# A graph network of four stages on one core: changed graph attentions, and an expert stage that takes the shared network, the gathers and the scatters in between its matmuls

### What is the reference?

```
alpha = leaky_relu(qi + kj, 0.2)
m = segment_max(alpha, dst);  e = exp(alpha - m[dst]);  z = segment_sum(e, dst)
a = e / (z[dst] + EPS)
out = segment_sum(a * oj, dst)
```

```
scores = sigmoid(x @ gate.T);  topk_score, topk_ids = top_k(scores.T, capacity)
xg = x[topk_ids]
out = (silu(xg @ Wg.T) * (xg @ Wu.T)) @ Wd.T * topk_score
y = zeros.at[topk_ids].add(out)
shared = (silu(x @ Ws_g.T) * (x @ Ws_u.T)) @ Ws_d.T
return y + shared
```

### What was edited?

**Attention.** (a) `edge_logits` gives q and k as rows with one group of six matmuls (weights `logit_w`, 2 x heads columns), right after the projection and ahead of `to_tokens`; `logit_columns` turns q into columns with four small transposes. (b) The counts enter as logarithms: `log_counts` makes mask + ln(max(count, 1)) in place of `cnt`, and `edge_max` adds that; the exp then gives the counted weight, and its sum comes as `accum_out` of ScalarE's exp. The multiplication in `edge_weights` is gone. (c) Weights are transposed as they are, which waits for the exp only, and the division by the sum comes after the aggregation: `inverse_row` multiplies ones by the diagonals to get the inverses as a row, ScalarE copies it, and VectorE multiplies. (d) In the last attention two heads are aggregated into one bank, in halves. A diagonal buffer may be written again when the row made of it is copied out.

**Experts.** The hardware loop is written out. Each pair has 18 units of two tiles, and single steps of other work stand after each: one of the 144 matmuls of the shared network's up part (banks 4 and 5), the next pair's place, gather (bank 6), the scatter of three chunks of this pair and three of the last one (bank 7), in which the shared network's down part for one or two chunks of its hidden features is summed as well. VectorE adds bank 7 straight to `XT`. Shared weights come in 36 tiles of 384 KB through a ring of eight, issued by GpSimd. The output goes in six transfers.

```diff
+        z_row = area(F_ + 8, 2, N)
+        shared_ring = area(E_, SRING, D)
+            for m in range(KC):
+                sp.wait_ge(dve_done.sem, dve_done.at(("experts_x", NPAIR - 1, m)))
+                sp.dma_start(io["out"][:, m, :], XT[:, m, :]).then_inc(out_done, 16)
...
+            for n, (c, kind) in enumerate(shared_tiles):
...
+                if kind < 2:
+                    pool.dma_start(to, io["weights"][SHARED_UP + 2 * c + kind, :, 0:D]).then_inc(shared_in[n % SRING], 16)
+                else:
+                    rows = io["weights"][SHARED_DOWN + c // KC:SHARED_DOWN + 2 * KC:2, :, c % KC * P:(c % KC + 1) * P]
...
             def weights_transposed(tag, h, r, buf):
 
-                pe.wait_ge(dve_done.sem, dve_done.at((tag, "diag", h)))
+                pe.wait_ge(act_done.sem, act_done.at((tag, "exp", h, r, NT - 1)))
...
+            def inverse_row(tag, h):
+
+                out = open_bank()
+                pe.wait_ge(dve_done.sem, dve_done.at((tag, "diag", h)))
+                for t in range(NT):
+                    ins = mm(out[:, t * P:(t + 1) * P], ones[:, :], diag[h % 2][:, t, :], last=t == NT - 1)
...
                     linear((tag, "xr", r), KC, tiles, source, ready if r == 0 else None)
+                    edge_logits(tag, heads, r, xr, after(bank_free, (tag, "xr", r)))
                     if r < relations - 1:
-                        to_tokens((tag, "xr_tok", r), xr, after(bank_free, (tag, "xr", r)))
-                    edge_logits(tag, heads, r, xr, after(bank_free, (tag, "xr", r)), q, k)
+                        to_tokens((tag, "xr_tok", r), xr)
+                    logit_columns(tag, heads, r)
...
+                to_tokens("x_rows", XN)
...
+                for n in range(SHARED_FIRST):
+                    shared_up(n // (2 * KC), n // KC % 2, n % KC)
...
                 for p in range(NPAIR):
+                    pe.wait_ge(act_done.sem, act_done.at(("x_gather", p, 1)))
+                    for u in range(UNITS):
+                        if u < 2 * FB:
+                            up_unit(p, u // 2, ("x_gate", "x_up")[u % 2])
+                            if u and u % 2 == 0:
+                                hidden_rows(p, u // 2 - 1)
+                        else:
...
+                            down_unit(p, half, j, out)
+                            if u == 2 * FB:
+                                last_hidden_rows(p)
+                        if shared_step(p, u):
+                            shared_up(*shared_step(p, u))
+                        if p and u < 3:
+                            scatter(p - 1, 3 + u)
+                        if p + 1 < NPAIR and u == 3:
+                            gather_place(p + 1)
+                        elif p + 1 < NPAIR and 4 <= u < 4 + KC:
+                            gather(p + 1, u - 4)
+                        if u >= UNITS - 3:
+                            scatter(p, u - (UNITS - 3))
...
+            def log_counts(relations):
+
+                for r in range(relations):
+                    act.wait_ge(dve_done.sem, dve_done.at(("at_least_one", relations, r)))
+                    nc.scalar.activation(cnt[r], cnt[r], ACT.Ln).then_inc(act_done.sem, act_done.tick(("log_count", relations, r)))
...
                 dve.wait_ge(dve_done.sem, dve_done.now())
                 if h >= 2:
 
-                    dve.wait_ge(bank_free.sem, bank_free.at((tag, "weights_t", h - 2, relations - 1, NT - 1)))
+                    dve.wait_ge(bank_free.sem, bank_free.at((tag, "z", (h - 2) // 2 if tag == "gat" else h - 2)))
```

More of the change, by code:

```diff
@@ new lines, in up_unit @@
+                def up_unit(p, b, kind):
+                    out = open_bank()
+                    slots = [take_x_tile(p, tiles) for e in range(2)]
+                    for k in range(KC):
+                        for e, rows in enumerate(half_rows):
+                            ins = mm(out[rows, :], x_pair[p % 2][:, k, rows], x_ring[:, slots[e], k * 512:(k + 1) * 512],
+                                     k == 0, k == KC - 1, k == KC - 1)
+                            if k == KC - 1 and e == 0:
+                                ins.then_inc(x_tile_free.sem, x_tile_free.tick())
+                    state["pending"] = x_tile_free
+                    ins.then_inc(bank_full.sem, bank_full.tick((kind, p, b)))
@@ L975, in _ @@
+                for m in range(3, KC):
+                    scatter(NPAIR - 1, m)
             norm_sums("ln6", XT, after(dve_done, "moe2_x"))
@@ L1431, in graph_attention @@
                 to_tokens("ft_rows", tokens(A_))
-                linear("res", KC, of(chunks(C_)))
+                for m in range(1, KC):
+                    res(m)
                 exps(0)
@@ new lines, in scatter, with places @@
+                def scatter(p, m):
+                    dve.wait_ge(agg_done.sem, agg_done.at(("experts", p, m)))
+                    v.tensor_tensor(XT[:, m, :], XT[:, m, :], bank[7][:, :], ALU.add).then_inc(
+                            dve_done.sem, dve_done.tick(("experts_x", p, m)))
+                def places(p):
+                    slots = place[p % 2].rearrange("p t (e s) -> p t e s", e=2)
+                    one = slot_iota[:, :].rearrange("p (a b s) -> p a b s", a=1, b=1)
+                    v.tensor_tensor(slots, one.to_broadcast([P, NT, 2, CAP]),
+                                         slot_of[:, :, 2 * p:2 * p + 2].rearrange("p t (e a) -> p t e a", a=1).to_broadcast([P, NT, 2, CAP]),
+                                         ALU.is_equal).then_inc(dve_done.sem, dve_done.tick(("x_place", p)))
```

590 lines of the change are left out of this document (334 added, 256 removed).

### What does the profiler show before the change?

How to read it: one execution, slowest core, us unless ns; L and a number is a source line. 1 busy time by engine, 2 the same in 40 slices (tenths; PEclk the granted TensorE clock), 3 DMA queues, 4 the chain that set the end, 5 groups by cost and what they waited for, 6 DMA issues and landing times.

```text
span 5279.4 us, 41695 instructions
## 1 busy us (share of the span) xinstructions
PE 4878.1 (92%) x16012; PEld 2327.2 (44%) x16030; DVE 1026.3 (19%) x1998; ACT 1011.0 (19%) x1736; POOL 29.6 (1%) x55
## 2 busy tenths in 40 slices
PE   8999999999999999988999999998899988888887
PEld 6444444444445545444444444444534433333333
DVE  3771111213101316012200000102721000000000
ACT  0121112232103326122201010102511111111111
POOL 0000000000000000000000000000000000000000
PEclk9999999999999999999999999898999999999999
DMA  2012222121231110103111212231034399999998
GB/s 111 1 68 81 69 69 76 58 66 48 89 95 56 52 60 1 56 20 104 56 60 59 75 44 90 77 100 52 9 104 150 147 409 412 413 408 413 413 417 369
DMA packets 111651, 720.40 MB, mean 136 GB/s; under 512 B 13120, under 2 KB 13312, under 8 KB 72624
## 3 DMA queue, kind: packets, MB, share of 16 engines
q1 hardware_dynamic: 107568, 689.09, 34.8%
q10 hardware_dynamic: 2016, 18.49, 0.9%
q0 software_dynamic: 1952, 11.18, 0.6%
HBM read 711.90 MB, written 6.82 MB: 136 GB/s over the span
## 4 chain that ended last, share of the span: by engine, by line
PE 81%; DMA 11%; DVE 4%; ACT 2%; issue 1%; SPq 0%; ACTq 0%; DVEq 0%
PE bank L353 75%; DMA mem<-in_experts 11%; PE bank L507 3%; PE bank L474 2%; PE bank L351 1%; DVE rstd L1556 1%; DVE mem L1813 1%; ACT mem L1266 0%; DVE mem L1795 0%; ACT mem L1000 0%; DVE mem L1791 0%; DMA mem<-in_edges 0%; DVE mem L1559 0%; ACT mem L1142 0%; DVE mem L1553 0%
## 5 line engine op out<-in xcount | busy, mean ns | idle before, releaser
L353 PE MATMUL bank<-mem 128*128 128x512 f32 (+6 forms) x11616 | 3953.2, 569 | 241.5 <-DMA mem<-in_experts 126.8
L353 PEld LDWEIGHTS bank<-mem 128*128 128x128 f32 (+3 forms) x11616 | 1721.6, 173 | 2434.5 <-issue 2306.6
L1000 ACT ACTIVATE mem<-bank,cols 128x512 f32<-128x512 f32 (+1 forms) x139 | 95.8, 689 | 976.2 <-PE bank L353 976.2
L1000 ACT ACTIVATE mem<-bank 128x512 f32<-128x512 f32 x174 | 104.0, 598 | 579.6 <-PE bank L353 563.8
L507 PE MATMUL bank<-mem 128*128 128x512 bf16 x798 | 177.8, 382 | 1.2 <-DVE mem L1642 0.3
L2037 DVE TENSOR_TENSOR mem<-mem,EV 128x512 f32<-128x512 f32 x48 | 33.2, 692 | 669.4 <-ACT EV L1512 669.4
L1566 DVE TENSOR_TENSOR mem<-mem,EV 128x512 f32<-128x512 f32 x48 | 33.2, 693 | 642.0 <-ACT EV L1011 642.0
L353 PE MATMUL bank<-mem,ones 128*128 128x512 f32 (+1 forms) x232 | 109.8, 646 | 25.8 <-ACT mem L1034 17.4
L507 PEld LDWEIGHTS bank<-mem 128*128 128x128 bf16 x816 | 79.9, 98 | 99.2 <-issue 3.8
L1791 DVE SCALAR_TENSOR_TENSOR mem<-mem 128x2048 f32<-128x2048 f32 x27 | 61.8, 2290 | 300.2 <-ACT mem L1266 300.1
L474 PE MATMUL bank<-mem 128*128 (+1 forms) x544 | 117.9, 379 | 1.2 <-ACT rstd L1037 0.8
(11 more groups left out here) (287 smaller groups left out, 2301.4 us busy)
## 6 DMA issues: line engine op xcount, KB each, us to landing
mem<-in_experts SPq DMA_DIRECT2D x282, 1536.0 KB, 12.8
mem<-in_weights SPq DMA_DIRECT2D x462, 512.0 KB, 3.6
mem<-in_experts ACTq DMA_DIRECT2D x6, 1536.0 KB, 14.7
mem<-in_feats ACTq DMA_DIRECT2D x3, 2048.0 KB, 22.1
scratch<-mem POOLq DMA_DIRECT2D x5, 1024.0 KB, 4.9
mem<-scratch POOLq DMA_DIRECT2D x5, 1024.0 KB, 7.2
mem<-in_feats ACTq DMA_DIRECT2D x1, 2560.0 KB, 34.9
mem<-in_xT SPq DMA_DIRECT2D x1, 1536.0 KB, 6.7
```

The source lines that it names most:

```text
L353: ins = nc.tensor.matmul(out, lhsT, rhs, start=start, stop=stop)
L1000: nc.scalar.activation(dst(m), src[0:width, :], func, scale=scale, **how).then_inc(bank_free.sem, bank_free.tick((label, m)))
```

### How long did it take before?

| | |
|---|---|
| median of 3 runs | 5286.51 us (5283.1 to 5288.95) |
| the profiled execution | 5281.22 us |
| its span, first to last instruction | 5279.4 us, 41695 instructions |
| busy in the span | PE 4878.1 (92%), PEld 2327.2 (44%), DVE 1026.3 (19%), ACT 1011.0 (19%), POOL 29.6 (1%) |
| read from HBM, written | 711.90 MB, 6.82 MB |
| mean granted TensorE clock | 0.968 |

### What happened to the run time?

Change in run time: -4.1%.

The kernel with the change takes 5069.5 us (median of 4 runs, 5063.2 to 5071.1); the kernel before took 5285.2 us beside it. The ratio is 0.9588, 95% interval 0.9573 to 0.9602. Forecast was 5056 us, in a range from 5025 to 5105. The profiled execution took 5071.1 us, its span is 5069.0; the sum of the prediction, laid on the span of before, gives 5049.3 for it. The 20 us between them are a shortfall of 27.5 in one stage and a surplus of 7.8 in the others.

A forecast was written before the change was run, and what follows sets the result against it. TensorE's queue was taken to bound up to about 4180 us, the expert-tile stream after. Terms -191.8, -50.3, +1 and +11 sum to -230.1: 5051.1 from the profiled 5281.2, 5056 as median, range 5025 to 5105.

The forecast's parts named there:

- Part 1, start: Expert stage: shared network leaves TensorE's path, so the first unit starts at about 3993.4 us instead of 4179.8.
- Part 1, stream: Expert tiles: 453.7 MB at 426.5 GB/s in 1063.8 us, plus 4 us for imperfect interleaving; all of Part 1 -191.8 us.
- Part 1, tail: End of the expert stage, from the last unit: about 18.6 us against 18.9 before, so no gain.
- Part 2: Logits of the six relations: 18.7, 17.1 and 16.6 us become 9.6, 9.6 and 8.0, twice; -50.3 us.
- Part 3: Softmax of the two relational attentions: savings and new serial steps sum to +1 us, bounds -12 and +15.
- Part 4: Last graph attention: VectorE waits for a pair's z to be copied out before new diagonals; +11 us, bounds -14 and +20.
- The rule that short idles make the clock swing: Copy phases of the first relational attention would also run at 1.2 GHz: 8 us more than the sum.
- B: Rival: TensorE bounds the expert stream, each insertion costing 0.3 us extra, 147 us per pair; 5116 us, chance 0.15.
- C: Rival: the new wait in the last attention doesn't bind, 8.6 us a head; 5031 us, chance 0.12.
- D: Rival: the shared network is not hidden in the expert stage, only the dips go; 5217 us, chance 0.05.
- E: Rival: slower than before, as the written-out pair loop waits for 38 instruction packets, 5540 us if in full; chance 0.05.

The follow-up runs named there:

- even order: Against the change: the shared network's 18 matmuls per pair moved out of units 15 to 17 and 0 to 2 into units 3 to 14; 5056.8 us.
- run without the shared bytes: Even order, most shared up and gate matmuls and all down matmuls left out, 28 of 36 shared tiles replaced by 8 KB transfers; 5025.4 us.
- early row: Against the change: last attention's row of inverse sums made and copied right behind the pair's transposes, ahead of the next head's exps; 5051.3 us.

### Why was the prediction right, and where it was off?

**What bounds the kernel.** Right. The two regimes are there: TensorE's order in the attentions, where taken-out work came off in full (logits -52.8 against -50.3), and the stream behind them, where 13 us less of TensorE's work a pair gave no more than the same work in even order (5057.5 against 5056.8). But the stream bounds it only just: TensorE's work is as long as the stream's, as the next part says.

**Part 1, start.** Right to 1.1 us: the first unit starts at 3948.43, 29.9 behind x_logit.

**Part 1, stream.** The term that failed, by 26.5 us; two steps of it did not hold. The first is "It keeps up by 3%". The prediction added up 133.4 us of TensorE's work for a pair; the even order shows 139.2 and 134.4 in turns, 136.8 in the mean, where the stream was reckoned at 136.9. The slack of 3.5 us a pair was not there, and in pairs with two down chunks TensorE needs more than the stream. (Of the terms, the gather was taken at 5.6 us and takes 6.4: a unit with a sixth of it 6.44, without 5.37. The rest was not taken apart.)

The second is "a lag of 6 us, and the ring holds 22 us". The lag was about right: 8.6 us a unit, as the long border has it (51.8 over six), but against 7.4 and not 7.6 a unit, 7.5 us. The 22 us were wrong. The ring has six tiles of 3.7 us each, but TensorE holds two while it works, so the transfers stand still once the other four have landed: 14.8 us, and from that goes the unit of 5.4 to 9 us in which nothing is freed. Some 6 to 9 us remain. The trace shows the ring running dry in that way: ahead of the long border an expert tile finds three or four others under way when it is issued and lands 12 to 17 us later; those issued at 4371.86 and 4380.79 find one, and land in 7.2 and 7.0. And the units with the gather, 6.44 us and one shared matmul of 0.86, take 7.3 against 7.4, so they give no time to catch up. The sign "slices at 426 without dips" did not come for that reason.

The even order shows the size: **15.6 us** of the 26.5. Laying out the runs of 512 bytes gave another **3.3** (1086.2 to 1082.9). The Trainium skill, DMA: Bandwidth & Descriptors, Why small descriptors are slow, gave an estimate of 2; the measurement, with ranges that just overlap, agrees in size; their whole cost may be larger, since TensorE holds the long pairs there. The remaining **7.6** and the margin of 4, which was meant for imperfect interleaving, are 11.6 us over the bare sum; in the run without the shared bytes 11.0 us are left as well. That run locates most of it: over 3990 to 4950 us its expert tiles come at 406.54 MB in 960 us, 423.5 GB/s, and at that rate the 443.5 MB take 1047.3 us instead of 1039.9, 7.4 of the 11; the other 3.6 lie in the stream's two ends. Why the rate is lower is open. In the kernels that do all the work, TensorE's 139.2 us in every long pair would hold the stage there even with a faster stream. The sum took the rate between the dips of the old loop as the rate without dips of the new one. The Trainium skill, Perfetto Trace Analysis, section Roofline, gives some 435 GB/s for the 16 transfer engines of a core that works alone; no run here held it over 24 us or more.

**Part 1, tail.** Right: 18.8 us from the last unit to the end.

**Part 2.** Right to 5%: 9.3 us where 9.6 were reckoned, and 7.4 in the third relation, whose 8.0 had been set too high.

**Part 3.** The sum of +1 came out as +0.6, out of terms that were each off by a few us. The stall for the logarithms was 3.4, as said (3.3), but the slow matmuls behind it, 1.7, were not in it. Between heads +3.3 and +4.9 were measured (39.4 and 41.0 against the 36.1 of before), where 1.2 for both and 4.5 for the clock were reckoned: together 8.2 against at most 5.7. The starts of the two attentions gave that back: the first aggregation begins 19.9 us after the first exp where 22 were reckoned, in the second attention 15.5 where 19 were. Twelve exps with their sums took 8.5 us (1958.82 to 1967.30) and not 10.3, twice. So the sum is right by terms that cancel. The granted clock was 0.57 over 2047 to 2057 us.

**Part 4.** The mechanism is right: the wait is in line 1977, it decides, and removing it gives 18 us. The periods of 25.1, 25.0, 26.2 and 25.0 us lie between the reckoned 24.4 and 26.7. From the first exps to the next linear it is 139.2 us (3627.18 to 3766.38), where 144 were reckoned, and the first exps start the 8.7 us earlier that were forecast. The other 3.3 of the 8.1 us between +2.9 and +11 are a misread row: the old attention ends at 3812.92, not at 3809.65, since the row of 3806.05 begins with 16 instructions of the two last heads and not 8, so its 124.4 us were 127.6.

**The rule that short idles make the clock swing** (the Trainium skill, TensorE: Matmul & The Clock Gate, A second HAM failure mode). The trace after bears it out in part: rows of 2.07 us instead of 1.12 and aggregations of 5.26 stand behind gaps of 6.07 and 3.16 us. Behind the gaps of about 1 us in the relational attention (1.05 at 1977.05) the rows still took 1.12, those behind the 2.51 us gap took 2.07 only a few rows later. In the stream the waits of 2.08, 2.10 and 2.34 us cost 1.7 us each, those of 1.84 and 1.85 nothing. The estimate of 8 us more than the sum did not come: the softmaxes are 0.4 us below it.

**Rivals.** B, TensorE as the bound of the stream: half of it came true. Its work is 136.8 us a pair, not the 147 of the rival but above the 133.4 of the forecast, and it holds the long pairs; the cause is not 0.3 us for each insertion. A short border is 45.77 us for 45.2 reckoned from its rows (five units of 5.38 + 0.86 + 1.72, one of 5.37), so an insertion costs some 0.04 us there. C, the wait that doesn't bind: refuted by the early row. D, the shared network not hidden: refuted, the stage is 164 us shorter. E, instruction fetches: refuted. TensorE's idle without a releaser is 7.0 us in nine goes in the whole stream, 2.0 at most and between down units, where the old loop had the same; the instruction queue brought 40 packets in the stage, close to the 38 that were reckoned, and 112 in the whole kernel against 85 before; none of them was waited for in a way that shows.

### What carries over to other kernels?

The slack of a ring is not its length: it is the tiles that may land while the consumer works, less the longest unit in which it frees nothing. Work put beside a stream has to be even unit by unit, not on average; moving six matmuls of 0.86 us a pair out of six full units gave 13 us at no cost. And where an engine and a stream are reckoned within 3% of each other, a term that is 0.8 us too low, as the gather's here, can decide which one binds. Last, before an engine waits for a result, look at what stands behind it in its queue: three of the gains here (18, 8 and 8 us) came from emitting the same instructions earlier or later, with nothing taken out.

### What did the runs show of the hardware?

A single core took 424 GB/s from memory in the mean of 960 us (the run without the shared bytes), 426 to 427 in stretches of 24 us in the old loop. Two queues share this rate by their bytes: 10.8 MB through the second cost 25.7 us of the launch, 420 GB/s, short runs and all. A transfer of a shared tile, 0.39 MB, landed 7.7 us after its issue in the middle of expert tiles that took 12.2, so a small one is not held behind the large ones of the other queue. Exps that also give their sum follow each other at 0.70 us where their operand is in memory:

```profile
1959.55 0.70 ACT L1423 ACTIVATE mem<-mem,stat 128x512 f32<-128x512 f32 x1
1960.16 0.18 ACT L1423 ACTIVATION_READ_ACCUMULATOR mem<-mem,stat 128x1 f32 x1
1960.25 0.70 ACT L1423 ACTIVATE mem<-mem,stat 128x512 f32<-128x512 f32 x1
```

The prediction had taken 0.86 from exps whose operand is in a bank. Without the sum twelve took 7.48, 0.62 each, so the sum costs 0.08 here. (The rows are of the change, first head.)
